# The search for a coming group's source rows ahead of the finished group's quotients, on VectorE

**Trace summary.** How to read it: one execution, slowest core, us unless ns; L and a number is a source line. 1 busy time by engine, 2 the same in 40 slices (tenths; PEclk the granted TensorE clock), 3 DMA queues, 4 the chain that set the end, 5 groups by cost and what they waited for, 6 DMA issues and landing times.

```text
span 1258.8 us, 26407 instructions
## 1 busy us (share of the span) xinstructions
PE 1200.3 (95%) x8396; PEld 1074.1 (85%) x8396; DVE 1048.1 (83%) x3248; ACT 726.9 (58%) x1917; POOL 832.9 (66%) x799
## 2 busy tenths in 40 slices
PE   5889999999999999999999999999999999999982
PEld 2689999999999999999998888888888888888761
DVE  4888888888889999999844798889888898888772
ACT  2757777777777777777752444444444444444540
POOL 4765656666666676675316447777777777777774
PEclk9999999999999999999967999999999999999996
DMA  6788999999999999999557445455555665556551
GB/s 186 225 286 282 312 316 319 309 328 312 319 339 338 328 322 346 331 318 330 199 181 247 156 132 159 152 181 189 189 176 176 195 194 193 179 190 193 175 190 52
DMA packets 122094, 300.36 MB, mean 239 GB/s; under 512 B 20795, under 2 KB 73674, under 8 KB 120228
## 3 DMA queue, kind: packets, MB, share of 16 engines
q1 hardware_dynamic: 83090, 200.57, 47.2%
q0 software_dynamic: 37680, 95.10, 24.1%
q10 hardware_dynamic: 1186, 3.00, 0.7%
HBM read 190.35 MB, written 167.21 MB: 284 GB/s over the span
## 4 chain that ended last, share of the span: by engine, by line
PE 84%; DMA 6%; DVE 4%; ACT 2%; issue 1%; POOL 1%; SPq 1%; ACTq 0%; DVEq 0%
PE psum L1220 14%; PE psum L1076 12%; PE psum L1092 8%; PE psum L1130 8%; PE psum L1274 7%; PE psum L1257 7%; DMA h_rows<-zh 6%; PE psum L1100 6%; PE psum L1116 5%; PE psum L1212 4%; PE psum L1107 3%; PE psum L1090 2%; PE psum L1245 2%; PE psum L1228 2%; PE psum L1232 2%; PE psum L1067 2%
## 5 line engine op out<-in xcount | busy, mean ns | idle before, releaser
L691 POOL DMA_INDIRECT rows<-h_rows,from_rows x196 | 228.1, 1164 | 99.3 <-issue 46.4
L691 POOL DMA_INDIRECT keep<-x,own_rows x196 | 191.1, 975 | 149.6 <-ACT zh L1362 102.9
L696 POOL DMA_INDIRECT nodes<-keep,end_rows x196 | 208.8, 1065 | 87.6 <-issue 59.1
L691 POOL DMA_INDIRECT rows<-x,src_cols_sb x196 | 201.8, 1030 | 77.1 <-issue 76.8
L1076 PE MATMUL psum<-keep,prod 128*128 128x128 f32 x1568 | 224.7, 287 | 5.4 <-DVE prod L850 5.3
L1076 PEld LDWEIGHTS psum<-keep,prod 128*128 128x128 f32 x1568 | 193.8, 194 | 9.2 <-DVE prod L850 5.0
L1220 PE MATMUL psum<-w_c_sb,turned 128*128 128x264 f32 x784 | 199.1, 387 | 0.3 <-ACT turned L1445 0.3
L1092 PE MATMUL psum<-w_b_sb,summed 128*128 128x64 f32 x1176 | 164.6, 276 | 0.0
L1460 ACT ACTIVATE total<-psum 128x264 f32<-128x264 f32 x196 | 76.0, 388 | 132.8 <-PE psum L1274 132.8
L1220 PEld LDWEIGHTS psum<-w_c_sb,turned 128*128 128x128 f32 x784 | 137.3, 190 | 17.1 <-ACT turned L1445 1.0
L1453 ACT ACTIVATE wh<-psum,scale 128x264 f32<-128x264 f32 x196 | 94.2, 481 | 96.6 <-PE psum L1220 96.6
(11 more groups left out here) (164 smaller groups left out, 2381.1 us busy)
## 6 DMA issues: line engine op xcount, KB each, us to landing
nodes<-x SPq DMA_DIRECT2D x100, 500.0 KB, 7.6
kept_rows<-keep SPq DMA_DIRECT2D x49, 768.0 KB, 9.5
keep<-kept_rows SPq DMA_DIRECT2D x49, 768.0 KB, 4.8
h_rows<-rows SPq DMA_DIRECT2D x49, 512.0 KB, 4.0
h_rows<-zh SPq DMA_DIRECT2D x47, 512.0 KB
lens_sb<-src_rows SPq DMA_DIRECT2D x49, 224.0 KB, 5.1
scan_mask<-mask_rows SPq DMA_DIRECT2D x49, 160.0 KB
rows<-x,src_cols_sb POOLq DMA_INDIRECT x196
```

The source lines that it names most:

```text
L691: pool.indirect_dma_start(into[g % D][:, u], None, table, bass.IndirectOffsetOnAxis(ap=index[:, t:t + 1], axis=0)).then_inc(landed[g % D], 16)
L696: pool.indirect_dma_start(io.nodes, bass.IndirectOffsetOnAxis(ap=sh.end_rows[:, t:t + 1], axis=0), target[g % D][:, u], None, bounds_check ...
```

**Old kernel.**

- time, median of 3 runs: 1255.9 us (1255.84 to 1260.14)
- the profiled execution: 1260.51 us, span 1258.8 us
- busy in the whole span: PE 95%, DVE 83%, POOL 66%, ACT 58%
- second stage: from about 700 us to the end
- one group in its steady part: 11.31 us (two successive starts of `find_rows`, 968.70 and 980.01 us)
- copy of one tile's totals by ScalarE (L1460): mean 388 ns
- GpSimd from 900 to 1000 us: 78.33 us busy in 72 instructions, 0.30 us between them

**Computes.**

```python
h = jnp.maximum(_layernorm(x), 0.0)
x = x + _L0_gnn_ref(h, edge_attr_4, edge_attr_10, ..., src, dst)
h = jnp.maximum(_layernorm(x), 0.0)
x = x + _L1_gnn_ref(h, L1_gnn_W, L1_gnn_a, src, dst)

def _L1_gnn_ref(h, W, a, src, dst):
    Wh = jnp.einsum('nf,hfd->hnd', h, W)
    ...
    e = jax.nn.leaky_relu(s1[:, src] + s2[:, dst], ALPHA)
    seg_max = segment_max(e, dst)
    ex = jnp.exp(e - seg_max[:, dst])
    denom = segment_sum(ex, dst)
    attn = ex / denom[:, dst]
    out = segment_sum(attn[:, :, None] * Wh[:, src], dst)
```

**Patch.** In turns 3 to 42 of the second stage, in which there is both a finished group and a coming one, `find_rows` stands ahead of `quotients` in VectorE's program. In all other turns only one of the two is there. No instruction is added or removed, and no other engine's program changes.

```diff
@@ VectorE, the loop over the turns of the second stage
                     weigh(j - 1)
                 if j >= NG - 1 and there(j - 1):
                     rescale(j - 1)
+                if there(j + AHEAD):
+                    find_rows(j + AHEAD, 7)
                 if there(j - 3):
                     quotients(j - 3)
-                if there(j + AHEAD):
-                    find_rows(j + AHEAD, 7)
                 if 1 < j < NG - 1:
                     rescale(j - 1)
                 if there(j + AHEAD + 1):
```

**Predicted.** The prediction took TensorE to bound the second stage; logits 1.49 us and exponentials some 0.33 us late still left a tenth of a microsecond to spare, so it forecast no change: 1256.5 us, range 1252 to 1267 us.

**Effect.** The edit cost 1.0% of the run time.

The kernel became slower: a median of 1265.8 us in four runs against 1255.87 us before; the ratio is 1.0101, with a 95% interval from 1.0055 to 1.0148. The profiled execution took 1266.00 us (span 1264.2), that of before 1260.51 us. These two differ by only 5.5 us, because the stage ahead of the change happened to end 8.7 us sooner in the later one (first copy of the maxima of the compared turns at 691.91 instead of 700.58 us). In the six traces of this case that moment lies between 691.2 and 705.1 us, so the times of single executions scatter by that alone, and the turns of the second stage are compared. From one copy of the maxima by ScalarE (L1466) to the 40th after it, the kernel before took 452.54 us, each turn 11.31 us, and the changed kernel 462.12 us. The last seven turns took 68.74 and 73.84 us. Together that is 14.7 us more; the median rose by 9.9 us.

What follows compares the result with a forecast made beforehand.

Steps and rivals of the forecast that it cites:

- What bounds the stage: Second stage: TensorE bounds it, busy 100 of 100 us from 900 to 1000 us; VectorE has 12 us to spare.
- The shift of VectorE's idle time: VectorE's wait moves from logits to look-up; logits 1.49 us late, exponentials some 0.33 us, TensorE still served in time.
- shift their phase and not their rate: GpSimd's scatters in the second stage come some 4 us later in a turn, at an unchanged rate.
- The strongest way to a slower kernel: Second stage: TensorE waits about 0.25 us for totals in each of 40 turns, giving 1266 us; over 0.5% slower: 0.28.

**Why the prediction was wrong.**

The prediction said no change, 1256.5 us with a range of 1252 to 1267 us; the kernel became 1% slower (1265.8 instead of 1255.87 us). The time lies inside the range, but a change came where none was forecast. Times within a turn are counted below from ScalarE's copy of the running maxima out of PSUM, one in each turn; the 40 turns are those of the steady part, and seven follow.

- **What bounds the stage: right.** TensorE was busy for 100 of 100 us in the kernel before, so earlier search results could gain nothing, and nothing was gained.
- **The shift of VectorE's idle time: right, nearly to the tenth.** Forecast were logits 1.49 us late and exponentials 0.33 us late, with TensorE still served in time. An undisturbed turn of the changed kernel shows 1.47 and 0.36 us, TensorE's next weights at the same 3.73 us of the turn, and a turn of 11.31 us as before.
- **The step that failed: that later scatters "shift their phase and not their rate", and so cost nothing.** They did come 4.1 us later in a turn (11.40 instead of 7.26 us after the copy of the maxima). What was left out is that SyncE's queue waits for the scatters: behind that wait stand the load of a group's kept rows, which TensorE's sum of weighted rows reads, and, in order, the load of the row of source nodes, from which VectorE makes the marks for the look-up. The first is used 11.6 us after the copy of the maxima and takes 4.7 us to land, so issued at 2.5 us it had 4.4 us to spare, and at 6.4 us only 0.5; in nine turns the scatters also took 0.3 to 1.8 us longer to land than the usual 1.4 us, for a cause that is not shown. The second was issued some 6.9 us ahead of its use before and 5.6 us with the change (964.06 to 969.68 us), and its median landing takes 5.4 us. In 11 turns of 40 the loads were then so late that the turn grew: the row of source nodes in all 11, the kept rows in nine.
- **The strongest way to a slower kernel was named wrongly.** The forecast gave 1266 us for a wait for ScalarE's totals in each of the 40 turns. The time came out there by chance: most turns lose nothing, and that wait, 3.3 us in six turns, appears where the load of the row of source nodes was late first.

**The main cause: loads that wait for GpSimd's scatters became late when GpSimd settled 4.1 us later in the turn.** The 40 turns went from 452.54 to 462.12 us, with TensorE waiting 7.5 us ahead of the sum that needs the kept rows and 3.3 us for totals; the last seven turns added 5.1 us. With VectorE's new order untouched, but the copies of the node table, for which GpSimd waits ahead of its first scatter, issued sooner, so that scatters followed the quotients by 3.5 instead of some 25 us, the 40 turns took 452.53 us, and the ratio to the kernel before was 0.9997 (0.9952 to 1.0041). A slower turn of GpSimd itself is not the cause: that distance stayed at 3.5 us there, and between 24.3 and 26.1 us in the changed kernel once GpSimd had settled. With the load of the row of source nodes put ahead of the wait for the scatters, 6.9 of the 9.6 us came back; how the loss divides between the two loads is not settled, since TensorE's wait for the kept rows fell there too, from 7.5 to 2.7 us.

**Why GpSimd settled later** rests on the traces and one run. GpSimd has no idle time beyond 0.30 us between instructions in the steady part, it is two turns behind what its semaphores allow since it waited 24 us for the copies at the start of the stage, and it falls into step with VectorE's multiplications: a gather that met the multiplication of the weights took 1.56 us instead of 0.97 and ended 0.26 us after it. The Trainium skill, SBUF — State Buffer, section "Who interferes with whom", says that a VectorE instruction with two inputs in SBUF contends with a GpSimd instruction that reads SBUF. The trace agrees in that this gather was held until the multiplication, which has both inputs in SBUF, had ended, though the gather's record begins 0.04 us before the multiplication's. The change put the multiplication of the quotients some 4 us later in the turn, and the scatters followed. With only that multiplication put back ahead of the search, the kept rows were loaded at 1.4 us of the turn, the 40 turns took 452.53 us, and the ratio was 0.9986 (0.9945 to 1.0027). That run also put VectorE's logits back at 0.40 instead of 1.87 us of the turn, so it does not by itself part late loads from late logits; the run with the early copies does. That GpSimd's place follows the multiplication is thus likely and not shown by itself: there the multiplication held the first scatter, and with the change the last gather. Late loads alone, without the new order, were not tried.

**What to carry to other kernels.**

When an instruction is moved on one engine, follow what stands behind its consumer in every queue: a load that waits for a scatter, and the unrelated load behind it, may have less time to spare than the engine that bounds the kernel. An engine of which the profile shows only the same small gap between instructions may have no slack, even if its busy share is 66%: here a lag that it had once taken on stayed through the steady part of the stage. Compare the time from a load's issue to its use with its landing time, turn by turn: here 4.4 us to spare shrank to 0.5, and in nine turns of 40 nothing was left.

**What the runs showed of the hardware that was not expected.**

- GpSimd kept one place in a turn for dozens of turns without an idle time that shows a semaphore wait, while instructions that met VectorE's multiplications were held to their end. The place differed from kernel to kernel: first scatter 7.3, 11.4, 5.7 and 1.3 us after the copy of the maxima (before, changed, multiplication put back, copies early; with the change in undisturbed turns only, and at 10.9 us behind some of the longer ones).
- Taking one scatter, about 1.3 us, from each of GpSimd's turns did not let it catch up: it followed the quotients by 16.7 us throughout, and one scatter per turn, held by the multiplication of the weights, took 2.25 us. Time that a held engine wins can show up as a longer instruction and not as idle time.
